# A two-layer graph network: places of edges worked out in the scatter pass, and another order of the first layer's beats on TensorE

## What was changed

The 49 marked running counts in the first layer are gone. In their place each group of 16 tiles is worked on by itself: `count_rows` makes a 49 x 16 mark and its sums by block, TensorE adds up what lies in lanes above and in groups before (`base_of_rows`), and `place_rows` turns this into the 16 columns of `posn`. Groups 0 and 1 are placed in the first layer (after beats 5 and 6), groups 2g+2 and 2g+3 in beat g of the scatter pass, g from 0 to 23, on VectorE between its products. The indices of the writes, before seven steps on GpSimd, are now worked out group by group on VectorE. In ordinary beats of the first layer TensorE's order is changed, and one of ScalarE's one-hot quads follows the exponentials.

```diff
+def count_rows(m, v, link, hit, bank, rowc, g):
+    n_s = [P, BLOCKS, G]
+    link(v.tensor_tensor(buckets_of(hit), m.blk[:, G * g:G * (g + 1)].unsqueeze(1).to_broadcast(n_s),
+                         bank[:, B_IOTA:B_IOTA + BLOCKS].unsqueeze(2).to_broadcast(n_s), ALU.is_equal))
+    return v.tensor_reduce(rowc, buckets_of(hit), AX.X, ALU.add)
+def base_of_rows(nc, m, bank, rowc):
+    base = bank[:, B_BASE:B_BASE + BLOCKS]
+    nc.tensor.matmul(base, m.above[:, :], rowc, start=True, stop=False)
+    return nc.tensor.matmul(base, m.const[:, C_ONE:C_ONE + P], m.run[:, :], start=False, stop=True)
+def place_rows(m, v, link, hit, upto, bank, rowc, ahead, g):
+    base, zero = bank[:, B_BASE:B_BASE + BLOCKS], bank[:, B_ZERO:B_ZERO + 1]
+    v.tensor_tensor(m.run[:, :], m.run[:, :], rowc, ALU.add)
+    link(v.tensor_tensor_scan(upto, hit, zero.to_broadcast([P, TILES]), 0.0, ALU.add, ALU.add))
+    link(v.tensor_tensor_scan(ahead, rowc, zero.to_broadcast([P, BLOCKS]), 0.0, ALU.add, ALU.add))
+    link(v.tensor_tensor(ahead, ahead, rowc, ALU.subtract))
+    link(v.scalar_tensor_tensor(base, base, -1.0, ahead, ALU.add, ALU.subtract))
+    for lo, hi in BUCKET_PARTS:                                  # (0, 25), (25, 49)
+        here, place = buckets_of(upto)[:, lo:hi, :], buckets_of(bank[:, 0:(hi - lo) * G])
+        link(v.tensor_tensor(place, here, base[:, lo:hi].unsqueeze(2).to_broadcast([P, hi - lo, G]), ALU.add))
+        link(v.tensor_tensor(here, buckets_of(hit)[:, lo:hi, :], place, ALU.mult))
+    link(v.tensor_reduce(m.posn[:, G * g:G * (g + 1)], upto.rearrange("p (n s) -> p s n", s=G), AX.X, ALU.add))
...
 # phase_attend, VectorE
-                        for n in range(RANKED_EARLY):
-                            rank_bucket(n)
+                    elif b.x in PLACED_AT:                       # (5, 6)
+                        first_places(PLACED_AT.index(b.x))
...
-                        if ranks:
-                            rank_scan(b.bucket, 0)
                         sums(b.before, 0)
-                        if ranks:
-                            rank_keep(b.bucket, 0)
                         sums(b.before, 1)
-                        if ranks:
-                            rank_scan(b.bucket, 1)
-                        sums(b.before, 2)
                         if b.starts:
                             scores(b)
-                        if ranks:
-                            rank_keep(b.bucket, 1)
+                        sums(b.before, 2)
                         sums(b.before, 3)
...
 # phase_attend, TensorE, an ordinary beat
                         turn(b, 0)
                         turn(b, 1)
+                        products(b)
                         spread(b, 0)
+                        spread(b, 1)
+                        turn(b, 2)
                         total(b, 0)
-                        turn(b, 2)
-                        spread(b, 1)
-                        total(b, 1)
-                        products(b)
                         turn(b, 3)
                         spread(b, 2)
+                        total(b, 1)
+                        spread(b, 3)
                         total(b, 2)
-                        spread(b, 3)
                         total(b, 3)
...
 # phase_scatter, VectorE: beat g
+                def indices(link, g):
+                    here = slice(G * g, G * (g + 1))
+                    dve.wait_ge(put_link, PUT_LINKS)
+                    link(v.tensor_tensor(to_aside[:, :], aside[:, here], m.posn[:, here], ALU.subtract))
+                    link(v.tensor_tensor(to_aside[:, :], to_aside[:, :], away[:, here], ALU.mult))
+                    v.tensor_tensor(idx[:, here], to_aside[:, :], m.posn[:, here], ALU.add).then_inc(idx_ready, 1)
...
                     v.tensor_tensor(OT[:, k, :, :], dstR[:, k, :, :], ...).then_inc(OT_ready, 1)
+                    if g < PLACED:                               # PLACED = 24
+                        count(2 * g + 2)
                     for q in range(QUADS):
                         ...
                         v.tensor_tensor(cross[:, k, QUAD * q:QUAD * (q + 1), 0:FEAT], ...).then_inc(back_ready, 1)
+                        if g < PLACED and q == 1:
+                            place(2 * g + 2)                     # place_rows, then indices
+                            count(2 * g + 3)
+                    if g < PLACED:
+                        place(2 * g + 3)
...
 # phase_scatter, TensorE: after the spreads of quads 1 and 3
+                        if g < PLACED and q % 2 == 1 and 2 * g + 2 + q // 2 < GROUPS:
+                            pe.wait_ge(rows_counted, 2 * g + 1 + q // 2)
+                            base_of_rows(nc, m, by_rows, rowc[:, :]).then_inc(rows_based, 1)
```

More of the change, by code:

```diff
@@ L175, in windows, with buckets_of @@
                                skip_runtime_bounds_check_because="each field is a block of nodes") for u in range(QUAD)]
+B_BASE, B_IOTA, B_ZERO = 400, 449, 511
+BUCKET_PARTS = [(0, 25), (25, BLOCKS)]
+def buckets_of(hit):
+    return hit.rearrange("p (n s) -> p n s", s=G)
+def count_rows(m, v, link, hit, bank, rowc, g):
[19 more added lines that the diff above has]
+    link(v.tensor_reduce(m.posn[:, G * g:G * (g + 1)], upto.rearrange("p (n s) -> p s n", s=G), AX.X, ALU.add))
 def pairs(engine, groups, emit):
@@ L414, in phase_nodes @@
         x_in = [sem(f"x_in{k}") for k in range(len(X_PARTS))]
[L415 to L419, removed]
+        chain, pe_w, pe_i, pe_t = (sem(n) for n in ("n_chain", "pe_w", "pe_i", "pe_tables"))
+        waug_ready, xt_psum, xt_ready, h_psum, h_ready = (
+            sem(n) for n in ("waug_ready", "xt_psum", "xt_ready", "h_psum", "h_ready"))
+        amask_ready, ff_ready, tables_ready, idx_done = (
+            sem(n) for n in ("amask_ready", "ff_ready", "tables_ready", "idx_done"))
         C = m.const
@@ L514, in _ @@
                 link(v.tensor_scalar(block_i[:, :], first_i[:, :], 7, None, ALU.arith_shift_right))
-                v.tensor_copy(first_f[:, :], first_i[:, :]).then_inc(first_ready, 1)
+                v.tensor_copy(first_f[:, :], first_i[:, :]).then_inc(tables_ready, 1)
                 node_rows(3)
@@ L520, in _ @@
                 node_rows(4)
-                dve.wait_ge(pe_f, 1)
+                dve.wait_ge(pe_t, 1)
                 half = TILES // 2
@@ L526, in _ @@
                     link(last)
-                v.tensor_tensor(cnt[:, 2:3], cnt[:, 0:1], cnt[:, 1:2], ALU.add).then_inc(cnt_ready, 1)
+                v.tensor_tensor(cnt[:, 2:3], cnt[:, 0:1], cnt[:, 1:2], ALU.add).then_inc(tables_ready, 1)
                 node_rows(5)
-                dve.wait_ge(pe_c, 1)
+                dve.wait_ge(pe_t, 2)
                 link(v.tensor_copy(crow[0:1, 0, :], bank[6][0:1, 0:RES]))
@@ L539, in _ @@
                 v.scalar_tensor_tensor(base[0:1, TILES:STEPS], crow[0:1, 3, :], float(P), crow[0:1, 2, :],
-                                       ALU.mult, ALU.add).then_inc(base_ready, 1)
+                                       ALU.mult, ALU.add).then_inc(tables_ready, 1)
                 node_rows(6)
@@ L546, in _ @@
                 v.tensor_copy(m.wtab[:, :], word_f[:, :])
-                dve.wait_ge(pe_b, 1)
+                dve.wait_ge(pe_t, 3)
                 for w in range(2):
@@ L608, in _ @@
                 pe.wait_ge(idx_done, 2)
-                pe.wait_ge(first_ready, 1)
+                pe.wait_ge(tables_ready, 1)
                 for w in range(2):
@@ L612, in _ @@
                                             first_f[0:1, w * TILES // 2:(w + 1) * TILES // 2], start=True, stop=True)
-                last.then_inc(pe_f, 1)
+                last.then_inc(pe_t, 1)
                 project(4)
                 project(5)
-                pe.wait_ge(cnt_ready, 1)
-                nc.tensor.matmul(bank[6][0:1, 0:RES], cnt[:, 2:3], C[0:RES, C_ID:C_ID + RES], start=True, stop=True).then_inc(pe_c, 1)
+                pe.wait_ge(tables_ready, 2)
+                nc.tensor.matmul(bank[6][0:1, 0:RES], cnt[:, 2:3], C[0:RES, C_ID:C_ID + RES], start=True, stop=True).then_inc(pe_t, 1)
                 project(6)
-                pe.wait_ge(base_ready, 1)
+                pe.wait_ge(tables_ready, 3)
                 for w in range(2):
@@ L622, in _ @@
                                             base[0:1, w * STEPS // 2:(w + 1) * STEPS // 2], start=True, stop=True)
-                last.then_inc(pe_b, 1)
+                last.then_inc(pe_t, 1)
 def phase_attend(nc, m):
@@ L669, in phase_attend @@
             sem(n) for n in ("turned", "filled", "meta_out", "s_chain", "p_chain", "o_chain", "border_ready", "factor_ready"))
[L670 to L673, removed]
+        blk, hit = m.blk, sb("hit", [P, TILES], I32)
+        trow = sb("trow", [P, TILES])
+        cntp, cumx = sb("cntp", [P, BLOCKS]), m.run
+        rowc, ahead = sb("rowc", [P, BLOCKS]), sb("ahead", [P, BLOCKS])
+        start_c, cnt_s = sb("start_c", [P, 1]), sb("cnt_s", [P, 1])
```

(98 more changed lines are left out.)

1 line of the change is left out of this document (removed).

## The program it belongs to

```python
def _L0(x, ef, W_node, W_edge, attn, (src, dst)):
    h = (x @ W_node.T).reshape(n, H, D)                       # H=8, D=16
    score = leaky_relu(s_src[src] + s_dst[dst] + s_edge)
    seg_max = maximum(segment_max(score, dst), 0.0)
    exp_s = exp(score - seg_max[dst])
    out = segment_sum(h[src] * exp_s / (segment_sum(exp_s, dst)[dst] + 1e-9), dst)
    return elu(out)
def _L1(r, e, a):                                             # e: 100000 x 128
    out = segment_sum(r[src] * e, dst)
    return out + segment_sum(r[dst] * e, src)
x = layernorm(x + _L0(x, edge_attr_16, ...))
x = layernorm(x + _L1(x, edge_attr_128, ...))
```

## Where the time went without the edit

| what | value |
|---|---|
| median of 3 runs | 3427.51 us (3424.42 to 3432.09) |
| profiled execution: its own time, its span | 3432.16 us, 3430.4 us |
| busy over the span | PE 53%, VectorE 57%, ScalarE 39%, GpSimd 69% |
| first and last gather of the first layer start at | 63.2 us, 1161.4 us |
| scan of beat 49 starts, last weighing starts | 1126.9 us, 1226.9 us |
| first write of the scatter pass, last of the 49 groups, last of all start at | 1306.7 us, 2295.3 us, 2355.9 us |

### Profiler output for the unedited kernel

How to read it: one execution, slowest core, us unless ns; L and a number is a source line. 1 busy time by engine, 2 the same in 40 slices (tenths; PEclk the granted TensorE clock), 3 DMA queues, 4 the chain that set the end, 5 groups by cost and what they waited for, 6 DMA issues and landing times. The chain is left out here.

```text
span 3430.4 us, 54925 instructions
## 1 busy us (share of the span) xinstructions
PE 1810.0 (53%) x9969; PEld 1671.6 (49%) x9969; DVE 1952.2 (57%) x4934; ACT 1330.9 (39%) x3873; POOL 2360.7 (69%) x2463
## 2 busy tenths in 40 slices
PE   3277777777777734343333333320556555656553
PEld 3276776776677733233233223320455555555553
DVE  6877767777767684222222222220777776777677
ACT  1154444444444631000000000000677777777662
POOL 2777777777767315777777777777577777777771
PEclk8577667677767866665665665665787877777776
DMA  4333333333333136475566655652766666566551
GB/s 117 63 72 74 70 70 70 66 72 68 69 66 64 39 88 180 142 197 161 158 161 170 162 158 161 175 127 60 200 184 182 169 169 179 163 172 170 163 144 49
DMA packets 685049, 430.91 MB, mean 126 GB/s; under 512 B 185620, under 2 KB 643630, under 8 KB 684718
## 3 DMA queue, kind: packets, MB, share of 16 engines
q1 hardware_dynamic: 603666, 255.15, 30.5%
q0 software_dynamic: 78336, 170.81, 18.2%
q10 hardware_dynamic: 2716, 1.37, 0.1%
HBM read 349.12 MB, written 77.99 MB: 125 GB/s over the span
## 5 line engine op out<-in xcount | busy, mean ns | idle before, releaser
L1588 POOL DMA_INDIRECT rows_by_src<-cross,idx_s x784 | 750.8, 958 | 293.3 <-issue 287.8
L798 POOL DMA_INDIRECT ring<-h_rows,src_idx x784 | 756.1, 964 | 272.8 <-issue 234.2
L1475 POOL DMA_INDIRECT share<-x_rows,src_idx x784 | 739.8, 944 | 263.4 <-issue 223.1
L1729 PE MATMUL bank<-acc_odd,OT_s 128*128 x1664 | 358.8, 389 | 695.1 <-DVE OT_s L1699 548.0
L1729 PEld LDWEIGHTS bank<-acc_odd,OT_s 128*128 128x128 f32 x1664 | 319.8, 273 | 734.6 <-issue 721.3
L1926 DVE TENSOR_TENSOR acc<-acc,bank 128x128 f32 x1664 | 464.9, 287 | 203.7 <-issue 118.9
L2000 PE MATMUL bank<-share,O_c 128*128 128x128 f32 x1568 | 307.1, 357 | 474.0 <-DVE share L1970 465.7
L1704 DVE TENSOR_TENSOR cross<-ea_s,bank 128x512 f32<-128x512 f32 x208 | 143.1, 688 | 722.1 <-DMA rows_by_src<-cross,idx_s 652.3
L2000 PEld LDWEIGHTS bank<-share,O_c 128*128 128x128 f32 x1568 | 266.5, 256 | 509.8 <-DVE share L1970 411.1
L1611 ACT COPY cross<-srcT 128x4 f32<-128x4 f32 x196 | 38.0, 197 | 912.1 <-DMA rows_by_src<-cross,idx_s 912.1
L1262 PE MATMUL bank<-ring,O_b 128*128 128x136 f32 x1664 | 341.3, 363 | 94.0 <-DVE ring L1155 85.3
(11 more groups left out here) (301 smaller groups left out, 2574.0 us busy)
## 6 DMA issues: line engine op xcount, KB each, us to landing
srow<-rows_by_src SPq DMA_DIRECT2D x98, 576.0 KB
dstR<-in_dst SPq DMA_DIRECT2D x98, 512.0 KB, 9.4
ea_s<-in_ea SPq DMA_DIRECT2D x98, 512.0 KB, 11.9
ea_c<-in_ea SPq DMA_DIRECT2D x98, 512.0 KB
ring<-h_rows,src_idx POOLq DMA_INDIRECT x784
rows_by_src<-cross,idx_s POOLq DMA_INDIRECT x784, 4.1
share<-x_rows,src_idx POOLq DMA_INDIRECT x784
ef<-in_ea SPq DMA_DIRECT2D x49, 128.0 KB
```

The source lines that it names most:

```text
L798: nc.gpsimd.indirect_dma_start(ring[:, x % RING, s, :], None, m.H, bass.IndirectOffsetOnAxis(ap=at, axis=0)).then_inc(rows_in[x % RING], 16)
L1475: nc.gpsimd.indirect_dma_start(m.got_rows[:, k, s, :], None, m.X1, at).then_inc(m.got[2 * QUADS + QUADS * k + q], 16)
L1588: p.indirect_dma_start(m.S, bass.IndirectOffsetOnAxis(ap=at, axis=0), cross[:, k, s, :], None).then_inc(put[k][q], 16)
L1729: last = nc.tensor.matmul(bank[q][:, u * P:(u + 1) * P], OT[:, k, QUAD * q + u, :], m.x1[:, bass.ds(blocks[u], 1), :].rearrange("p b f -> ...
```

## On the chip

The kernel now needs 2.4% more time.

| | before | changed |
|---|---|---|
| median | 3429.8 us (3424.42 to 3433.97) | 3512.0 us (3507.39 to 3513.38) |
| ratio, 95% interval | | 1.0238 (1.022 to 1.0257) |
| profiled span | 3430.4 us | 3511.6 us |

What follows compares the result with a forecast made beforehand. Gathers were to bound the first layer and VectorE the scatter pass: 3427.5 - 74 + 67 = about 3421 us, stated as 3423 because small waits are easily missed; 8 in 10 between 3392 and 3455.

Steps and rivals of the forecast that it cites:

- 74 us off the first layer: First layer: VectorE's beats get 4 us shorter, gathers alone set the pace, beat 49 begins near 1050 us; 74 us saved.
- 67 us on in the scatter pass: Scatter pass: 24 beats x 2.7 = 65 us, plus 2 us for the count ahead of the first product.
- GpSimd, with two buffers, can't win it back: Scatter pass: VectorE's 22.8 us beat exceeds GpSimd's 20.2, and GpSimd can't recover the excess, 24 x 2.7 = 65 us.
- Two in a beat and the old 5.0 make 22.8: Scatter pass, beats 0 to 23: two placed groups at 8.8 to 8.9 us each plus VectorE's old 5.0 make 22.8 us.
- strongest way to the other side: Scatter pass: links and waits for the base make VectorE's beat 24 us; pass grows by 93 us, kernel takes 3447 us.
- The last reduction of a placement: Scatter pass, VectorE: one term of the cost of placing a group, put at 0.95 us.
- the small operations: Scatter pass, VectorE: small ones, indices and links, put at 1.8 us for each placed group.
- the old work of a beat: Scatter pass, VectorE: about 5.0 us a group, 2.28 for the one-hot and four products of 0.69.
- Without that idle time 980: First layer: the 784 gathers, 1027.8 us from first to last start, take 980 without 48.2 us idle, 20.0 a group.
- Beat 49 can begin near 1050: First layer: group 48 is in at about 1045 us, so beat 49, whose scan started at 1126.9, can begin near 1050.
- The new order on TensorE then buys almost nothing, since TensorE waits for rows: First layer: with the gathers setting the pace, TensorE's changed order gains almost nothing.

## Review

### Why the prediction was wrong

It foresaw 3423 us, in a range from 3392 to 3455, and a near balance: 74 us off the first layer, 67 us on in the scatter pass. Measured was 3512 us, slower by 2.4%: 39 us off, 117 on, and 3 us in the stages behind them. That the gathers would set the pace of the first layer and VectorE that of the scatter pass was right. Both sizes were missed to the same side, and the effect of the new instruction orders was put at almost nothing.

**The main cause: with two placements in every beat of the scatter pass, VectorE's beat takes 25.3 us, and GpSimd's writes need only 20.2.** Before, GpSimd set the pace with 20.2 us for a group's 16 writes, and VectorE was 25% busy. With two groups placed in each of 23 beats VectorE was 87% busy, and the pass lasts 117.4 us longer; 23 x 5.1 = 117. When the same work was spread so that three groups share two beats, beats of 25.3 and 16.3 us took turns, 20.8 on average, the pass was only 23 us over the old length and the kernel took 3421.8 us, 90 us less. "GpSimd, with two buffers, can't win it back" holds where every beat is over its pace; where a short beat follows each full one, most is won back.

**The step that failed there: "Two in a beat and the old 5.0 make 22.8".** As the sum of VectorE's own work that was right. A kernel that only moved the second placement behind the next beat's one-hot had no wait left before its products and a beat of 22.7 to 22.8 us, and its pass was 60.0 us longer than before, where the sum had 67 (23 beats and not 24 hold two placements, and 22.8 - 20.2 is 2.6 and not 2.7). What the term left out is order: the one-hot, TensorE's spread and the product hang on each other, and with nothing else ready to run between them but one count of 1.9 us, VectorE stood 1.2 and 0.8 to 1.2 us before the first two products. The same chain is in the trace of before (TensorE starts spreading 0.9 us after the end of the one-hot there too), but there VectorE waited 9 us for buffers in any case. The excess over GpSimd's pace is small against the beat, so it is sensitive: 2.6 us more double it from 2.5 us to 5.1. The rearranged kernel measured the missing term whole: its pass was 57.4 us shorter than that of the changed kernel, and it took 3457.6 us, 54 less. The prediction's strongest way to the other side had longer waits, a beat of 24 us and 3447 us. It gave them 1.2 us a beat where they cost 2.6, and sought them in links and the wait for the base, where the trace shows none.

Inside the work two errors cancelled. The last reduction of a placement, taken at 0.95 us, takes 1.46 us for 784 elements read 64 bytes apart, while the first, over as many elements lying side by side, takes 0.97; the running count took 1.8 us and not 1.9, the small operations 1.6 and not 1.8, and the old work of a beat 4.7 and not 5.0. The Trainium skill, "SBUF — State Buffer", section "Door 1: The DMA port swizzle", says that reads which pass to a new 16-byte line at each access lose speed; the trace agrees in direction, with 1.46 against 0.97 us, though the two reductions also differ in type and in the number of sums (16 and 49), which no run separates.

**The first layer: "I take 74 us off the layer" was 39.** Three parts:

- "Without that idle time 980": the idle 48.2 us were taken off the 784 gathers of the ordinary groups, but they belong to all 832; only 38.6 us of them stand before the 784. These took 988 us once nothing held them, which is 1027.8 less 38.6 to within 1 us: 8 us missed.
- "Beat 49 can begin near 1050": its weighing began at 1062.5 us, 62 us sooner than before and not 74. Most of that is the 8 us above, the rest in the beats just before it.
- "The new order on TensorE then buys almost nothing, since TensorE waits for rows" was wrong for the beats after the last ordinary gathers. From beat 49 to 56 the kernel before needed 101 us and the changed one 123. With the old orders on TensorE, ScalarE and VectorE all put back it was 103 us, the scatter pass started 18.8 us sooner and the kernel took 3493.8 us in place of 3512.0. The new order puts the first total 5.2 us behind the weighing that it needs (1151.85 to 1157.05 us in the changed kernel); in the kernel before, and with the old orders back, it follows after 1.27 us (1155.35 to 1156.62; 1151.80 to 1153.07). That reading is from the timeline; that the set of orders is the cause is shown, which of its parts is not, nor how much of the loss comes by way of the granted clock (0.75 over these beats against 0.81; at an equal 0.77 the last three intervals took 49.9 us against 43.1). TensorE's order put back alone made the kernel slower still, 3551.9 us; VectorE then waited 95.9 us in 28 scores, against 16.6, for a spread that this order brings later.

What was right: the gathers took over the pace of the first layer, their waits for room fell from 48.2 to 0.9 us; GpSimd's 20.2 us a group in the scatter pass held wherever VectorE stayed under it; and the later stages moved by only 2.9 us.

The two causes nearly add: the spread placements were worth 90 us and the old orders 18, and with both the kernel took 3397.2 us, 115 less than the changed one and 0.8% under the kernel before (ratio 0.9897 to 0.994). The idea of the change, taking 4 us a beat from VectorE where the beats held back the gathers, is worth 29 us here; how the work was packed on the other side, and the new orders, turned it into a loss.

### What to carry to other kernels

Work moved under another engine's pace is free only up to that pace, taken over as many beats as the buffers between the two engines can even out. Here, with two buffers, 25.3 us in every beat cost 5.1 us each, but a beat of 25.3 us followed by one of 16.3 cost only the 0.6 us by which their mean is over 20.2; longer runs of full beats with longer rests behind them were not tried. Count the waits of the work's own chain into its beat, although the trace of before hides them. Where the excess is the small difference of two large numbers, look at what stands idle between dependent steps before trusting the sum of the durations. An instruction order tuned while one engine holds the beat back is to be judged in the beats where nothing does, and orders of engines that hand work to each other are to be changed, or undone, together.

### What the runs showed of the hardware

A running count over 784 elements took 1.78 us, nearly twice the 0.97 us of a tensor operation of the same size. The Trainium skill, "DVE: opcode table, instruction layouts, handler registers and perf-mode slots", section 6, says that the built-in scan runs at half throughput; the trace agrees. A reduction over 784 elements 64 bytes apart took 1.46 us, half as long again as one over as many lying side by side; it was the one duration that was clearly missed.
